# Moving the product with V ahead of the first q half in the first attention's unit

### Which function is being tuned?

```python
def _L0_xattn_ref(latents, context, Wq, Wk, Wv, Wo):        # 32 heads of 128, 4 KV heads
    hidden_states = jnp.concatenate([context, latents], axis=1)
    q = (latents @ Wq).reshape(b, q_len, N_KV_HEADS, N_GROUPS, HEAD_DIM)
    k = (hidden_states @ Wk).reshape(b, kv_len, N_KV_HEADS, HEAD_DIM)
    v = (hidden_states @ Wv).reshape(b, kv_len, N_KV_HEADS, HEAD_DIM)
    scores = jnp.einsum('bqhgd,bkhd->bhgqk', q, k) * scale
    attn = jax.nn.softmax(scores.astype(jnp.float32), axis=-1).astype(q.dtype)
    out = jnp.einsum('bhgqk,bkhd->bqhgd', attn, v)
    return out.reshape(b, q_len, N_HEADS * HEAD_DIM) @ Wo

x = x + jnp.tanh(g_xattn[0]) * _L0_xattn_ref(_layernorm(x, axis=-1), ctx_4096, ...)
```

### What does the change do?

On TensorE the product with V is issued ahead of both halves of the q projection, where before it stood between them. The number of instructions, their operands and their semaphores stay as they are, and the other engines' programs are untouched.

```diff
             if g or i:
                 pe_wo(pe, g, i - 1, 1)
+            pe_pv(pe, g, i, last)
             pe_q(pe, g, i + QLEAD, 0)
-            pe_pv(pe, g, i, last)
             pe_q(pe, g, i + QLEAD, 1)
             if not last:
                 pe_jobs0(pe, g, i)
```

### What did one profiled run look like?

How to read it: one execution, slowest core, us unless ns; L and a number is a source line. 1 busy time by engine, 2 the same in 40 slices (tenths; PEclk the granted TensorE clock), 3 DMA queues, 4 the chain that set the end, 5 groups by cost and what they waited for, 6 DMA issues and landing times.

```text
span 1524.5 us, 23805 instructions
## 1 busy us (share of the span) xinstructions
PE 1505.0 (99%) x8608; PEld 1323.7 (87%) x8608; DVE 1054.0 (69%) x2266; ACT 800.5 (53%) x1620; POOL 516.8 (34%) x397
## 2 busy tenths in 40 slices
PE   9999999999999999999999999999999999999998
PEld 8888888888888888888888888899899899988887
DVE  4787778867788677887831516888887888884232
ACT  6554454544455454555533334666655565665443
POOL 4121111211112111111344444766766776640000
PEclk9999999999999999999999999999999999999999
DMA  6000100010000000100133334111111210003322
GB/s 194 23 17 26 42 29 28 15 33 24 28 29 28 15 28 15 28 22 14 46 101 89 95 107 124 50 34 57 56 41 42 69 41 21 18 14 73 73 73 89
DMA packets 102481, 74.46 MB, mean 49 GB/s; under 512 B 33904, under 2 KB 89200, under 8 KB 102384
## 3 DMA queue, kind: packets, MB, share of 16 engines
q1 hardware_dynamic: 102384, 73.23, 16.4%
HBM read 71.12 MB, written 2.10 MB: 48 GB/s over the span
## 4 chain that ended last, share of the span: by engine, by line
PE 93%; DVE 3%; POOL 1%; issue 1%; ACT 1%; DMA 0%; DVEq 0%; POOLq 0%; ACTq 0%
PE bank_a L515 20%; PE bank_s L515 8%; PE bank_b L515 8%; PE bank_s L560 7%; PE bank_b L624 6%; PE bank_t L624 6%; PE bank_t L1510 6%; PE bank_t L1220 5%; PE bank_t L515 4%; PE bank_t L597 3%; PE bank_s L1465 3%; PE bank_t L1499 2%; PE bank_s L611 2%; PE bank_s L608 2%; PE bank_s L609 2%; PE bank_s L597 2%
## 5 line engine op out<-in xcount | busy, mean ns | idle before, releaser
L1110 POOL TENSOR_TENSOR prob<-prob,ones 128x256 f32<-128x256 f32 x64 | 39.3, 614 | 579.8 <-ACT prob L829 579.8
L515 PE MATMUL bank_a<-xT_hi,wq_hi 128*128 128x256 f32 (+1 forms) x504 | 169.0, 335 | 0.2 <-DVE qT_lo L965 0.2
L515 PE MATMUL bank_a<-xT_hi,wq_lo 128*128 128x256 f32 (+1 forms) x504 | 168.9, 335 | 0.0
L515 PE MATMUL bank_a<-xT_lo,wq_hi 128*128 128x256 f32 (+1 forms) x504 | 168.8, 335 | 0.0
L955 DVE TENSOR_REDUCE nmax<-bank_s 128x1 f32<-128x320 f32 x256 | 115.5, 485 | 71.2 <-PE bank_s L560 71.2
L829 ACT ACTIVATE prob<-bank_s,nmax 128x320 f32<-128x320 f32 x256 | 133.9, 535 | 27.2 <-DVE nmax L955 27.2
L884 ACT ACTIVATE oT_hi<-bank_s 128x512 fp32r<-128x512 f32 x62 | 37.1, 598 | 142.9 <-PE bank_s L611 142.9
L515 PEld LDWEIGHTS bank_a<-xT_hi,wq_hi 128*128 128x128 f32 x504 | 95.4, 189 | 12.1 <-issue 0.8
L515 PEld LDWEIGHTS bank_a<-xT_lo,wq_hi 128*128 128x128 f32 x504 | 95.5, 189 | 11.0
L515 PEld LDWEIGHTS bank_a<-xT_hi,wq_lo 128*128 128x128 f32 x504 | 95.5, 189 | 9.7
L983 DVE SCALAR_TENSOR_TENSOR x_sb<-bank_b,gain,x_sb 128x512 f32<-128x512 f32 x128 | 94.9, 741 | 0.4 <-PE bank_b L624 0.3
(11 more groups left out here) (325 smaller groups left out, 4868.5 us busy)
## 6 DMA issues: line engine op xcount, KB each, us to landing
stage<-in_wq SPq DMA_DIRECT2D x16, 512.0 KB, 3.7
stage<-in_wo SPq DMA_DIRECT2D x16, 512.0 KB, 3.7
stage<-in_wq1T SPq DMA_DIRECT2D x16, 512.0 KB, 3.7
stage<-in_wo1T SPq DMA_DIRECT2D x16, 512.0 KB, 3.6
stage<-in_wg0T SPq DMA_DIRECT2D x22, 256.0 KB, 3.0
stage<-in_wu0T SPq DMA_DIRECT2D x22, 256.0 KB, 3.4
stage<-in_wd0T SPq DMA_DIRECT2D x22, 256.0 KB, 3.6
stage<-in_wg1T SPq DMA_DIRECT2D x28, 128.0 KB, 2.4
```

Of the source, the lines that this page charges most:

```text
L515: mm = pe.matmul(out_ap, a(c), b(c), start=first and c == chunks[0] and n == 0, stop=last and c == chunks[-1] and n == len(passes) - 1)
```

### What were the times without the change?

| | before |
|---|---|
| median of 3 runs | 1526.9 us (1526.26 to 1528.16) |
| the profiled execution's own time | 1526.3 us |
| its span | 1524.5 us |
| PE busy | 1505.0 us (99%) |
| PEld / DVE / ACT / POOL busy | 1323.7 / 1054.0 / 800.5 / 516.8 us |
| PE share of the chain that ended last | 93% |
| PE busy in 60 to 160 us / 160 to 260 us | 100.00 / 99.94 us |
| DVE busy in the same stretches | 80.31 / 76.14 us |
| granted TensorE clock | 1.00 in every stretch |

### What was expected?

TensorE was taken to bound the kernel, so only waits could move the time. About 1.8 us in six units and 1.2 us in the first, with no gain, summed to +3.0 us: 1529.5 us, range 1526.8 to 1532.0.

### Did it help?

Change in run time: +0.28%.

| | before | after |
|---|---|---|
| median of 9 runs | 1527.67 us (1526.25 to 1528.55) | 1531.04 us (1530.4 to 1534.38) |
| ratio | | 1.0028, 95% interval 1.0020 to 1.0036 |
| profiled execution, and its span | 1526.3 us, 1524.5 us | 1532.17 us, 1530.4 us |
| PE busy | 1505.0 us (99%) | 1507.0 us (98%) |

The changed kernel is slower by 0.28%, about 4.3 us (0.0028 x 1527). The two medians are only 3.4 us apart, the two means 4.1 us. The single times of the kernel before lie at 1526.0 to 1527.0 or at 1527.6 to 1529.0 with none between, so a median of nine shifts with how many fall in each group. The changed kernel has as many instructions as before, 23805.

What follows compares the result with a forecast made beforehand.

Steps and rivals of the forecast that it cites:

- the case given a chance of 0.35: Whole kernel: slower by over 0.2%, chance 0.35.
- the likeliest one: Whole kernel: time within 0.2% of the kernel before, chance 0.60; faster by over 0.2% had 0.05.
- About 53 of the 60 units neither gain nor lose: Ordinary units: chunk 2 ready at 408.89, before the product's new start at 409.27, so no time change.
- 0.2 us, 0.3 with the weight load: Units 13 and 15, three groups: chunk 2 comes after the product's new start; six such units cost about 1.8 us.
- The backlog named for these units: Units 13 and 15: VectorE is behind because K and V pieces of the unit before also load it; about 1.8 us.
- 1.2 us more: Very first unit: no Wo product between transposes and product, so the product waits for VectorE's low part; 1.2 us.
- On the gain side I find nothing: After the product: oT comes 1.36 us sooner, but TensorE showed no wait for it, so no gain.
- The hidden waits in front of Wo: In front of Wo in every unit: short waits for oT hidden in modelled matmul ends; 0.1 us in 60 units gives 1521 us.

### Why the prediction came true, and which terms were too small

The prediction was 1529.5 us with a range of 1526.8 to 1532.0; the kernel took 1531.04 us. The direction, the mechanism and the places held; the sum of the costs, 3.0 us, was too small by nearly a third (4.3 us by the ratio, 4.39 us by the traces), so that the outcome, slower by 0.28% (interval 0.20% to 0.36%), fell into the case given a chance of 0.35 and not into the likeliest one, within 0.2%. The forecast stood 3.0 us above a kernel before of 1526.5 us, while its median beside the changed kernel was 1527.67; so 1.2 of the 1.5 us between forecast and measured median come from that base and only 0.4 from the cost. How close the two times are says little of the terms; the traces below judge them.

**The main cause.** The changed kernel is 0.28% slower because the product with V is now ahead of 1.36 us of q projection, while what it waits for, the low part of the short chunk (chunk 2) that VectorE makes, comes when it did. In seven of the 60 units that part is late, TensorE stands still where the old order ran q matmuls, and nothing later gives the time back: these units became 4.12 us longer, and three more 0.27 us. With the old order put back only in the very first unit and in units 13 to 15 of the first three groups, the kernel took 1526.37 us, the time of before (1526.68 us on that chip); with the new order only in those ten units it took 1532.04 us.

**"About 53 of the 60 units neither gain nor lose": nearly right.** An ordinary unit took 10.37 to 10.38 us in both traces. In the ordinary unit behind a unit 15, chunk 2 was ready 0.39 us ahead of L604, the first matmul of the product (413.63 against 414.02). But the term missed unit 14 of the three groups, which has no idle time listed and was longer by 0.08 to 0.11 us. There not VectorE's load but ScalarE's copy is late: VectorE itself stands idle for 1.08 us ahead of L993. In the first group chunk 2 was ready at 206.75 (206.06 + 0.69) and L604 started at 206.92, where full pace gives 206.69 + 0.23 = 206.92, and the matmul behind it came 0.29 us later instead of 0.23. So 50 units are untouched, not 53.

**"0.2 us, 0.3 with the weight load" in units 13 and 15: the term that was too small.** The prediction took the lateness of chunk 2 and 0.1 us for a weight load that can't be hidden. The wait measured 0.44 to 0.49 us. In unit 15 of the second group the lateness was right at 0.21 us (403.07 against 402.86). The restart was under-estimated: 0.15 us pass from the end of VectorE's instruction to the start of L604 (403.07 to 403.22), and 0.08 us more until the second matmul (0.31 in place of 0.23). 0.21 + 0.15 + 0.08 = 0.44. Six such units make 2.80 us where 1.8 was said. The Trainium skill, in "TensorE: Matmul & The Clock Gate", section "Step-by-step: what each phase is for", says that the next weights load while the present matmul runs and that the matmuls keep program order; the trace agrees: at full pace a weight load of 0.19 us disappears, while at the wait the load of L604 starts at 559.14 behind a ready time of 559.02, only 0.03 us ahead of its matmul, and the q matmuls, six of which the old order ran at this place, stayed behind it.

**The backlog named for these units: right.** That VectorE's two subtractions for the next group's K and V make chunk 2 late was told from the code and one row. With both cut from 1.06 to 0.21 us of VectorE's time, and TensorE's program that of the changed kernel, the kernel took 1528.35 us, 1.0008 times the kernel before beside it where the changed kernel took 1.0028 times, and units 13 and 15 returned to 12.15 and 10.71 to 10.72 us.

**"1.2 us more" in the very first unit: right**, it was 1.32. No Wo product stands there between the transposes and the product, and the first half of q had filled that time. The prediction took the old start of the product as 47.9 from another row; it was 47.78. VectorE set that start before the change too (chunk 2 ready at 47.63), so nearly the whole shift of 1.36 us was lost. With the product only half as early, 0.68 us, this unit paid 0.68 us and units 13 to 15 took what they took before: 1527.31 us.

**"On the gain side I find nothing": right.** With the new order in the 50 other units alone the ratio was 1.0001 (interval 0.9992 to 1.0010). The hidden waits in front of Wo, which could have given 1521 us, are not there: in an ordinary unit of the kernel before the Wo matmuls already followed each other 0.23 to 0.24 us apart, but for 0.31 us once behind the transposes, and the same gaps stand in the changed kernel, where oT comes earlier.

### What carries over to other kernels?

On the engine that bounds a kernel, moving a consumer ahead of independent work brought nothing here, where that engine showed no wait, and it spent slack: compare the shift with the slack of the worst unit, not of an ordinary one, since here 7 late units of 60 made nearly all of the loss. The units to look at are the first one, where the work in front is missing, and those in which the supplying engine carries extra work. Price a new TensorE wait as its lateness plus the restart, here 0.21 + 0.23 us (up to 0.28 in the other five), not by the idle time listed (0.20), and keep independent matmuls in front of the operation that depends on another engine's last result.

### What did the runs show of the hardware that was not expected?

The listed idle time is not what a wait costs. The six waits in units 13 and 15 were listed at 0.20 us each, 1.2 in total, and these units became 2.80 us longer, for the modelled end of the matmul ahead covers 0.16 us of each wait (0.39 listed against a pace of 0.23), and the restarted matmul is followed 0.31 us later instead of 0.23. In the first unit it is the other way round: 1.72 us were listed and 1.32 lost, since in the old order 0.20 us were listed ahead of q and the product was held until chunk 2 was ready as well.

The kernel's first 20 us come in two forms, whatever the order of the units. Granted clock is the figure behind the last bracket. The kernel before:

```profile
12.00:14.00 2.00, 2.00 (x20) 2.00 (x19) 1.77 (x5) 1.79 (x4) 1.92 (x5) 1.00 1.05 384
```

and the changed kernel:

```profile
12.00:14.00 2.00, 2.00 (x11) 2.00 (x11) 1.56 (x5) 1.92 (x4) 1.92 (x5) 0.50 1.05 388
```

From 12 to 14 us the clock is at half, 1.2 GHz, and 11 matmuls fit where 20 did. In front of it TensorE had been idle for 2.06 us (its wait for ln_out, L457); the runs that kept the full clock had idled there for at most 1.48 us, and the two other profiles with a low clock in this stretch (0.54 with less work for VectorE, 0.50 with the product half as early) for 1.94 and 2.56 us. The Trainium skill, in "TensorE: Matmul & The Clock Gate", section "What's actually happening", says that the clock has these two levels and falls after idling; the rows agree. It goes with the later start of the first unit (45.99 against 44.59), 1.4 us of the 5.9 by which the two spans differ, at instructions that the change doesn't touch. In all three profiles with the low clock the first unit starts at 45.99 to 46.16 us, in the three others at 44.45 to 44.81. The whole executions agree: the three with the low clock are in the longer half of the times of their kernels (1532.17, 1529.67 and 1528.77 us), the three others in the shorter half.

The traces also show which end of that idle time moves. TensorE opens with 44 transposes of the identity (L749), then waits for ln_out. The kernel before:

```profile
1.67 7.59 PE L749 MATMUL bank_a<-ident 128*128 128x128 f32 x44 [1.67 <-POOL ident L2138]
10.44 0.66 PE L475 MATMUL bank_t<-ident,ln_out 128*128 128x128 f32 x4 [1.18 <-ACT ln_out L457]
```

and the changed kernel:

```profile
1.67 6.58 PE L749 MATMUL bank_a<-ident 128*128 128x128 f32 x44 [1.67 <-POOL ident L2138]
10.31 0.66 PE L475 MATMUL bank_t<-ident,ln_out 128*128 128x128 f32 x4 [2.06 <-ACT ln_out L457]
```

The wait ends at nearly the same time, but the transposes end 1.0 us earlier. They start 0.21 us apart at first and 0.11 us apart later; the pace doubles at 7.0 us in the kernel before and at 4.9 us in the changed one, at 4.5 and 5.3 us in the two other profiles with the low clock and at 6.8 and 7.8 us in the two others without it. The column of the granted clock prints 1.00 in these first 10 us of both kernels, so it does not show what doubled the pace. Why the pace doubles sooner in some executions, and whether the idle time alone lowers the clock afterwards, stays open.
